# Four decay banks and two spread-row banks in PSUM for state-space groups of 374 columns, with the delta spreads issued two units ahead

## The edit

For a unit of a group of at most 512 columns (`narrow`), the decays go to bank `u % 4` of `work` in place of one of two two-bank places, and the spread dx rows alternate between the fifth and sixth bank in place of one two-bank place. With this TensorE's wait before a delta spread names an earlier scan (u-4 in place of u-2, and at the start of the first narrow group the scans that still read those banks), its wait before a dx spread names the product before the last, and the delta spread for unit u+2 is issued at unit u. Units of 748 and 750 columns keep their places, waits and order.

```diff
+        def narrow(u):
+            return u < total and groups[u // UNITS].width <= BANK
+
+        def decay_at(u):
+            return u % 4 * BANK if narrow(u) else DECAY[u % 2]
+
+        def spread_at(u):
+            return SPREAD + dve_units(u) % 2 * BANK if narrow(u) else SPREAD
+
+        def scans_over(u):
+            if not narrow(u):
+                return u - 1
+            return u - 3 if narrow(u - 4) else u - (1, 2, 2, 3)[u % UNITS]
+
+        def products_over(u):
+            n = dve_units(u)
+            return n - 1 if narrow(u) and narrow(pool_free(n - 1)) else n
+
+        def pool_free(n):
+            return next(u for u in range(total) if not on_pool(u) and dve_units(u) == n)
...
                 def spread_delta(u):
                     gr, k, h = place(u)
                     if u >= 2:
-                        pe.wait_ge(scanned, u - 1)
+                        pe.wait_ge(scanned, scans_over(u))
...
-                    spread_rows(DECAY[u % 2], gr, k, h, 0).then_inc(delta_ready, 1)
+                    spread_rows(decay_at(u), gr, k, h, 0).then_inc(delta_ready, 1)
...
                     if u:
-                        pe.wait_ge(dbx_ready, dve_units(u))
-                    spread_rows(SPREAD, gr, k, h, 1).then_inc(spread_ready, 1)
+                        pe.wait_ge(dbx_ready, products_over(u))
+                    spread_rows(spread_at(u), gr, k, h, 1).then_inc(spread_ready, 1)
...
+                spread_to = 0
                 for u in range(total):
-                    if u + 1 < total:
-                        spread_delta(u + 1)
+                    target = u + 2 if narrow(u + 1) and narrow(u + 2) else min(u + 1, total - 1)
+                    while spread_to < target:
+                        spread_to += 1
+                        spread_delta(spread_to)
```

More of the change, by code:

```diff
@@ L503, in _ @@
                     act.wait_ge(delta_ready, u + 1)
-                    at = DECAY[u % 2]
+                    at = decay_at(u)
                     if gr.layer and u % UNITS == 0:
@@ L543, in product @@
                     dve.wait_ge(spread_ready, n + 1)
-                    dve.tensor_tensor(dbx[n % 3][:, 0:gr.width], work[:, SPREAD:SPREAD + gr.width], repeated(b_rep, gr, h),
+                    dve.tensor_tensor(dbx[n % 3][:, 0:gr.width], work[:, spread_at(u):spread_at(u) + gr.width], repeated(b_rep, gr, h),
                                       ALU.mult).then_inc(dbx_ready, 1)
```

## What the kernel has to compute

```python
def _ssm_layer(x, A_log, Dp, W_dbc, W_dt, b_dt):
    A = -jnp.exp(A_log)
    dbc = jnp.einsum('ble,ce->blc', x, W_dbc)
    delta, Bm, Cm = jnp.split(dbc, [DT_RANK, DT_RANK + N_STATE], axis=-1)
    delta = jax.nn.softplus(jnp.einsum('blr,er->ble', delta, W_dt) + b_dt)
    dA = jnp.exp(delta[..., None] * A)
    dBx = (delta * x)[..., None] * Bm[:, :, None, :]
    ...
    _, hs = jax.lax.associative_scan(combine, (dA, dBx), axis=1)   # h[t] = dA[t]*h[t-1] + dBx[t]
    y = jnp.einsum('blen,bln->ble', hs, Cm)
    return y + Dp * x
for i in range(NUM_LAYERS):          # 3 layers
    x = _ssm_layer(x, A_log[i], D[i], W_dbc[i], W_dt[i], b_dt[i])
    if i < NUM_LAYERS - 1:
        b, l, d = x.shape
        x = x[:, :l // 2 * 2].reshape(b, l // 2, 2, d).mean(axis=2)
```

## Baseline

| | |
|---|---|
| time, median of 3 runs | 2928.83 us (2925.82 to 2935.7) |
| the profiled execution's own time | 2943.42 us |
| its span in the trace | 2940.9 us |
| mean granted TensorE clock | 0.936 of full speed |
| TensorE busy in the span | 2456.2 us (84%) |
| VectorE | 2438.4 us (83%) |
| GpSimd | 1924.3 us (65%) |
| ScalarE | 1516.5 us (52%) |

### Its profile

The page is one execution under the profiler, slowest core; times in us unless marked ns, Lnnn a source line. Parts: engine busy times, 40 slices in busy tenths (PEclk is TensorE's granted clock), DMA queues, the critical chain, the costliest instruction groups (busy, mean ns, idle before and its releaser), DMA issues. The chain is left out here.

```text
span 2940.9 us, 37752 instructions
## 1 busy us (share of the span) xinstructions
PE 2456.2 (84%) x12089; PEld 882.5 (30%) x12089; DVE 2438.4 (83%) x2557; ACT 1516.5 (52%) x3014; POOL 1924.3 (65%) x1455
## 2 busy tenths in 40 slices
PE   6888888888888888888888888877888886889898
PEld 2222222222222222222222222213653434542432
DVE  4999999999999999999999988896745556832555
ACT  4444544544444454555555455544655644555565
POOL 4999999999999999999999988895100001000000
PEclk8999999999999999999999989898878998789999
DMA  4223232323232323233332313422000024200000
GB/s 157 92 87 104 76 109 71 108 74 106 78 103 76 105 74 105 82 117 101 87 107 75 100 53 95 107 69 86 1 1 1 1 62 123 61 1 1 1 1 11
DMA packets 100446, 210.94 MB, mean 72 GB/s; under 512 B 15088, under 2 KB 45808, under 8 KB 99632
## 3 DMA queue, kind: packets, MB, share of 16 engines
q1 hardware_dynamic: 100272, 208.82, 24.2%
HBM read 176.34 MB, written 32.42 MB: 71 GB/s over the span
## 5 line engine op out<-in xcount | busy, mean ns | idle before, releaser
L602 POOL TENSOR_TENSOR ssm_weighed<-ssm_state,ssm_c_rep 128x750 f32<-128x750 f32 (+2 forms) x960 | 1361.2, 1434 | 107.8 <-DVE ssm_state L561 101.6
L509 ACT ACTIVATE work<-work,a_neg 128x750 f32<-128x750 f32 (+3 forms) x960 | 784.2, 817 | 718.9 <-PE work L316 712.3
L316 PE MATMUL work<-ssm_stack,ssm_weights 96*128 96x512 bf16 (+3 forms) x2867 | 731.5, 337 | 325.5 <-DVE ssm_state L561 302.9
L561 DVE TENSOR_TENSOR_SCAN ssm_state<-work,ssm_dbx 128x750 f32<-128x750 f32 (+2 forms) x576 | 904.4, 1596 | 19.9 <-ACT work L511 13.8
L366 PE MATMUL ysum<-ssm_weighed,ssm_weights 128*64 128x375 f32 (+1 forms) x3584 | 809.3, 531 | 0.0
L561 DVE TENSOR_TENSOR_SCAN ssm_state<-work,ssm_pool_dbx 128x750 f32<-128x750 f32 (+2 forms) x384 | 616.4, 1605 | 11.5 <-ACT work L511 9.5
L592 POOL TENSOR_TENSOR ssm_pool_dbx<-ssm_rows_in,ssm_b_rep 128x750 f32<-128x750 f32 (+2 forms) x384 | 547.6, 1426 | 38.0 <-DMA ssm_rows_in<-dx_rows 38.0
L544 DVE TENSOR_TENSOR ssm_dbx<-work,ssm_b_rep 128x750 f32<-128x750 f32 (+2 forms) x576 | 497.5, 864 | 39.8 <-PE work L316 39.4
L316 PEld LDWEIGHTS work<-ssm_stack,ssm_weights 96*128 96x128 bf16 x2867 | 185.4, 99 | 1101.9 <-DVE ssm_state L561 689.1
L366 PEld LDWEIGHTS ysum<-ssm_weighed,ssm_weights 128*64 128x64 f32 x3584 | 182.1, 138 | 286.8 <-issue 256.9
L461 ACT ACTIVATE ssm_part<-ysum 128x375 bf16<-128x375 f32 (+1 forms) x140 | 67.6, 484 | 123.9 <-PE ysum L310 123.9
(11 more groups left out here) (439 smaller groups left out, 2661.1 us busy)
## 6 DMA issues: line engine op xcount, KB each, us to landing
ssm_rows_in<-dx_rows SPq DMA_DIRECT2D x614, 187.5 KB, 3.3
split<-ssm_part SPq DMA_DIRECT2D x60, 281.2 KB, 4.1
ssm_stack<-split SPq DMA_DIRECT2D x30, 562.5 KB, 6.9
ssm_rows_in<-dx_rows SPq DMA_DIRECT2D x52, 187.0 KB, 3.3
ssm_rows_in<-dx_rows SPq DMA_DIRECT2D x102, 93.5 KB, 2.7
skewL<-atL2pad SPq DMA_DIRECT2D x16, 282.0 KB, 3.6
dx_rows<-ssm_delta_x SPq DMA_DIRECT2D x12, 375.0 KB, 2.5
atL2sh<-skewL SPq DMA_DIRECT2D x16, 280.5 KB, 3.1
```

Source lines behind the costliest of these rows:

```text
L316: mm = pe.matmul(work[:, start + a:start + b], selector[:, 128 * (k % 16):128 * (k % 16) + 128], stack[gr.i % 2][k // 16][:, 2 * h + t, a: ...
L509: op = act.activation(later, later, ACT.Exp, scale=a_neg[:, PAIRS * gr.layer + k:PAIRS * gr.layer + k + 1])
L561: dve.tensor_tensor_scan(state[u % RING][:, 0:gr.width], work[:, at:at + gr.width], source[:, 0:gr.width], 0.0, ALU.mult, ALU.add).then_in ...
L602: pool.tensor_tensor(weighed[u % PAST][:, 0:gr.width], state[u % RING][:, 0:gr.width], repeated(c_rep, gr, h), ALU.mult).then_inc(weighed_ ...
```

## Measured

The kernel now needs 0.72% less time.

The changed kernel takes 2908.82 us (median of 6 runs, 2906.38 to 2915.08) against 2929.85 us for the kernel before in the same comparison (6 runs, 2925.82 to 2935.7): 21.0 us less, a ratio of 0.9928 with a 95% interval of 0.9911 to 0.9944. The profiled execution took 2908.93 us, its span is 2906.9 us.

The account below looks back on a forecast made before the run. VectorE's 24.3 us idle was mostly removable, limited by GpSimd (at most 22.4 us) and TensorE; 205 operations at 26 per 20 us take 158 us, 15 less, taken as 13: 2928.8 - 13 = 2916 us, range 2908 to 2928.

Parts of the forecast that it names:

- The direction: Whole kernel: chance 0.63 for faster by over 0.3%, 0.33 for within 0.3%, 0.04 for slower.
- the mechanism: 374-column groups: late delta spreads and exps idle VectorE 24.3 of 172.9 us; four places, spread two units ahead, remove most.
- the sum: Whole kernel: 13 us saved in the 374-column stage, 2928.8 - 13 = 2916 us.
- The mis-sized term: 374-column stage: 205 VectorE operations at 26 per 20 us take 158 us, 15 us less; 13 taken for slow-clock stretches.
- The bound from GpSimd: 374-column stretch: GpSimd's own work is 107.2 + 43.3 = 150.5 of 172.9 us, so at most 22.4 us come off.
- The limit from TensorE: 374-column stage: TensorE loses no work, was busy 18.23 of 20 us at clock 0.74; slow-clock stretches miss the full pace.
- The way to the other side: In and after the stage: denser TensorE issue lowers its clock, gain eaten, 6 us more lost, 2935 us; slower chance 0.04.
- What the stage saves reaches the end: After the 374-column stage: all later work follows in series, so the 13 us saved should reach the kernel's end.

## Review

### Why the prediction was right, and too small

The prediction was 2916 us, with 2908 to 2928 as range, and the kernel took 2908.8 us, close to the lower end of it. The direction and the mechanism hold; the sum was too small: 13 us forecast, 21.0 us measured. The range held by a narrow margin: it allowed for 21 us at most, and the stretch in the trace lost 25.6 us.

"Stretch" is the time from the start of the first to the start of the last scan of 374 columns in a profiled execution. A "spread" is TensorE's writing of a delta or dx row over the partitions of PSUM, a "place" the part of PSUM that it writes, and a "product" VectorE's forming of dBx.

- The mechanism, that VectorE idled 24.3 us of a 172.9 us stretch because the spread of unit u+1 could start only when scan u-1 had freed its place, is shown. After the change VectorE idles 3.1 us and the stretch is 147.3 us. With the new places but the old waits and order it stays at 169.4 us; with the new waits as the only difference from that it is 150.9 us, and the kernel takes 2908.79 us. The granted clock is not behind this: at the same 0.91 the stretch was 169.4 us with the old waits and 157.6 us with four decay places, their new waits and the spread two units ahead. The main cause of the gain is therefore that TensorE no longer has to wait for the latest scan and the latest product before it writes the next rows.
- The prediction named four decay places and the spread two units ahead as what makes the decays early. Half of that is wrong. Decay places alone leave 14.0 us of idle time (stretch 159.6 us), since TensorE, which issues in order, then waits at the one spread place instead (for products 40.9 us instead of 8.2). Both kinds of places are needed. The second dx place alone brings nothing (172.7 us). The two units ahead are not needed: without them the kernel takes 2908.79 us against 2908.82 us.
- The mis-sized term is the stage after the change. I took the pace of one good 20 us of the trace of before, 26 VectorE operations, as that of the stage after the change: 158 us for the 205 operations. That window still had VectorE idle for 1.96 of its 20 us, so it was no ceiling. It was not even the best one of that trace (VectorE is the third busy time):

```profile
1840.00:1860.00 20.00, 17.32 (x78) 6.37 (x76) 18.00 (x27) 12.41 (x38) 18.08 (x23) 1.00 0.46 122
```

Its 27 operations would have given 152 us, still too long. Without waits VectorE does up to 30 operations in 20 us (one that a window's edge cuts counts in both windows, so such counts run a little high). Subtracting the idle time itself would have done better: 172.9 - 24.3 = 148.6 us, against the 147.3 us measured.

- The bound from GpSimd, at most 22.4 us (172.9 us less its 150.5 us of work), was passed: the stretch lost 25.6 us. I had added up mean durations (849 and 848 ns). In the timeline of the changed kernel five units of GpSimd's work (five weighings, two products) take 5.63 us, from 1820.17 to 1825.80 us, 0.805 us for each operation. The records of consecutive operations overlap by some 45 ns, which over 179 operations is 8 us: GpSimd's work is 144 us and not 150.5 us. With 33 us of its work cut away, by forming only 2 columns in 51 of its operations, the stretch was still 145.9 us, so it was no limit.
- The limit from TensorE, for which I took 2 us off, did not show. In one 20 us window it was busy 19.11 us at full clock and VectorE was still busy all the time; at a granted clock of 0.91, with TensorE busy 16.77 us, likewise.
- The way to the other side, a lower granted clock from denser issue, did not come: over 1720 to 1850 us TensorE was busy 114.25 us instead of 109.41, and the mean granted clock was 0.96 instead of 0.87.
- "What the stage saves reaches the end" holds within the error: 25.6 us in the stretch of the one traced execution, 21.0 us (16 to 26 us) in the timed runs.

Open: why the granted clock was higher after the change, and what the 3.5 us are that new places with old waits gained. They may come from the places, or from the granted clock (0.91 in that trace, 0.87 before), or be the spread of executions.

### What to carry to other kernels

When an engine that issues in order fills several small rings of buffers, count the places of every ring it passes: one ring too short holds all of them, and the wait then shows at the other tile. To size such a gain, subtract the bottleneck's idle time before its instructions from the length of the stage, and don't take as the limit a good window of the old trace, which still has waits in it, or a sum of record durations, which overlap: the changed kernel's VectorE records of 68.4 + 47.0 + 40.0 = 155.4 us lie within a stretch of 147.3 us. A wait of an engine that is ahead costs nothing: TensorE's weight loads waited for scans 40.7 us in the changed kernel and 42.1 us in the kernel before (1720 to 1850 us).

### What the runs showed of the hardware that was not expected

One VectorE operation of 374 columns with both inputs in SBUF (`delta_x`, the product of `relu` and `xc`) took 0.52 us in the kernel before and 2.82 us in the kernel with all the new places but each delta spread issued only one unit ahead (the old order). VectorE and GpSimd in the timeline of that second kernel (TensorE's rows left out):

```profile
1738.28 2.45 POOL L626 TENSOR_TENSOR ssm_weighed<-ssm_state,ssm_c_rep 128x374 f32<-128x374 f32 x3
...
1739.12 2.82 DVE L593 TENSOR_TENSOR ssm_delta_x<-ssm_relu,xc 128x374 f32<-128x374 f32 x1
...
1740.69 0.85 POOL L616 TENSOR_TENSOR ssm_pool_dbx<-ssm_rows_in,ssm_b_rep 128x374 f32<-128x374 f32 x1
```

GpSimd ran without a gap until 1740.69 + 0.85 = 1741.54 us, and `delta_x` ended 0.40 us later, at 1741.94 us. It waited through the end of the three joined weighings and a whole product that started 1.57 us after it, not through one operation.

A gap in GpSimd's work is not always what ends such a wait. In the changed kernel the operation took 0.81 us and ended in the midst of three joined weighings, which took 2.76 us together where three took 2.46 us elsewhere:

```profile
1738.76 2.76 POOL L626 TENSOR_TENSOR ssm_weighed<-ssm_state,ssm_c_rep 128x374 f32<-128x374 f32 x3
...
1740.00 0.81 DVE L593 TENSOR_TENSOR ssm_delta_x<-ssm_relu,xc 128x374 f32<-128x374 f32 x1
```

The operation of 748 columns took 3.74 us in the kernel with the old order, 2.24 us in the changed one, and 1.43 us before. With GpSimd relieved, both operations are back at their times of before, as its timeline shows:

```profile
1742.62 0.53 DVE L593 TENSOR_TENSOR ssm_delta_x<-ssm_relu,xc 128x374 f32<-128x374 f32 x1
...
1814.88 1.43 DVE L593 TENSOR_TENSOR ssm_delta_x<-ssm_relu,xc 128x748 f32<-128x748 f32 x1
```

Even the 1.43 us hold some waiting. In the kernel before:

```profile
1832.91 0.85 POOL L602 TENSOR_TENSOR ssm_weighed<-ssm_state,ssm_c_rep 128x374 f32<-128x374 f32 x1 [0.53 <-DVE ssm_state L561]
...
1833.12 1.43 DVE L569 TENSOR_TENSOR ssm_delta_x<-ssm_relu,xc 128x748 f32<-128x748 f32 x1
```
